# Residual load and row store moved ahead of the next input load, and router logits in PSUM bank 7, in a gated cross-attention and mixture-of-experts kernel

## The edit

In each round SyncE issues the load of `xres` and the store of `x1` behind their own wait for the projection banks and ahead of the wait for the normalisation and the load of `xin`. The router's logits are written to PSUM bank 7 instead of bank 3: there they follow the second transpose of `x2` and come before the last score transpose of the next round's second half.

```diff
@@ FEW_ROUND
-                (("score", 1, 2), 5), (("inv", 1), 1), (("x2t", 0), 4), (("x2t", 1), 7), (("score", 1, 3), 6), (("logits",), 3),
+                (("score", 1, 2), 5), (("inv", 1), 1), (("x2t", 0), 4), (("x2t", 1), 7), (("score", 1, 3), 6), (("logits",), 7),
                 (("max",), 5)])
@@ block.sync
             def few_body(b, w):
                 wait_reg(sp, full[w.bank(("st", 1, 3))], w.before(("st", 1, 3)) + 1)
                 few_keys(b + 1)
-                load_x(b + 3, x_row(b, 3))
                 if has(b, -1):
                     for i in range(2):
                         wait_reg(sp, free[w.bank(("proj", i))], w.before(("proj", i)) + 1)
                     load_xres(b)
                     store_x1(b - 1)
+                load_x(b + 3, x_row(b, 3))
```

## The computation

```python
x = x + tanh(g_xattn[0]) * xattn(layernorm(x), ctx, ctx, mask, ...)   # softmax(q k^T / 4, masked) v, then wo, bo
x = x + tanh(g_ffn[0]) * ffn(layernorm(x), router_w, router_b, expert_up, expert_down)

def ffn(x, ...):
    logits = x_flat @ router_w + router_b
    top_w, top_idx = top_k(softmax(logits), 2)
    comb = sum(top_w[..., None] * one_hot(top_idx, 8), axis=1)
    for e in range(8):
        h = gelu(x_flat @ expert_up[e].T, approximate=False)
        output = output + comb[:, e:e + 1] * (h @ expert_down[e].T)
```

## Baseline

| | before |
|---|---|
| median time | 708.58 us |
| profiled execution, time | 711.91 us |
| profiled execution, span | 710.1 us |
| mean granted TensorE clock | 0.966 |
| TensorE busy | 640.4 us (90%) |
| VectorE busy | 412.3 us (58%) |
| ScalarE busy | 348.8 us (49%) |
| GpSimd busy | 223.8 us (32%) |
| `xres` load, issue to landing | 5.2 us (median of 7) |

### One profiled run, no edit

How to read it: one execution, slowest core, us unless ns; L and a number is a source line. 1 busy time by engine, 2 the same in 40 slices (tenths; PEclk the granted TensorE clock), 3 DMA queues, 4 the chain that set the end, 5 groups by cost and what they waited for, 6 DMA issues and landing times.

```text
span 710.1 us, 15340 instructions
## 1 busy us (share of the span) xinstructions
PE 640.4 (90%) x5119; PEld 578.7 (81%) x5120; DVE 412.3 (58%) x1024; ACT 348.8 (49%) x625; POOL 223.8 (32%) x180
## 2 busy tenths in 40 slices
PE   2688999989899676799999999999999999999993
PEld 1556667666566476799999999999999999999993
DVE  5757988889889887545436363363363363333331
ACT  4346747546565523554436363554363454444440
POOL 2500032424424427772313131313232222223231
PEclk9989999989999887999999999999999999999997
DMA  7441323324236216476325353335262323232232
GB/s 238 123 160 33 108 56 124 123 69 148 83 105 193 78 67 218 125 212 177 54 42 154 63 156 58 45 65 145 46 163 47 46 46 46 47 45 50 42 53 23
DMA packets 74255, 68.81 MB, mean 97 GB/s; under 512 B 27120, under 2 KB 68592, under 8 KB 74224
## 3 DMA queue, kind: packets, MB, share of 16 engines
q1 hardware_dynamic: 51616, 33.97, 17.1%
q0 software_dynamic: 14736, 21.90, 16.1%
q10 hardware_dynamic: 7872, 12.58, 5.3%
HBM read 39.85 MB, written 25.56 MB: 92 GB/s over the span
## 4 chain that ended last, share of the span: by engine, by line
PE 65%; DVE 17%; issue 7%; POOL 4%; ACT 3%; DMA 2%; DVEq 1%; POOLq 0%; SPq 0%; ACTq 0%
PE ps L837 61%; DVE st L1352 2%; DVE MX L1687 2%; PE ps L1277 2%; PE ps L899 2%; POOL routed L2047 2%; DMA raw<-in_mask 1%; DVE OT_r L1715 1%; DVE lg L1536 1%; POOL out_rows L2056 1%; DVE x L1724 1%; POOL routed L1995 1%; ACT xn L539 1%; ACT prob L686 1%; DVE mv L1355 1%
## 5 line engine op out<-in xcount | busy, mean ns | idle before, releaser
L837 PE MATMUL ps<-dn_r,hr_r 128*128 128x256 f32 x1728 | 222.5, 281 | 0.0
L837 PE MATMUL ps<-xet_r,up_r 128*128 128x256 f32 x1728 | 215.0, 281 | 5.4 <-issue 4.9
L837 PEld LDWEIGHTS ps<-xet_r,up_r 128*128 128x128 f32 x1728 | 207.2, 191 | 7.2 <-issue 6.7
L837 PEld LDWEIGHTS ps<-dn_r,hr_r 128*128 128x128 f32 x1728 | 209.5, 188 | 0.0
L2105 POOL DMA_INDIRECT out_rows<-ye,meta x68 | 106.9, 1572 | 280.6 <-DVE ye L1928 261.0
L1868 DVE TENSOR_TENSOR hr_r<-hf,hr_r 128x512 fp32r<-128x512 f32 x144 | 99.6, 692 | 157.1 <-ACT hf L790 157.0
L789 ACT ACTIVATE hr_r<-ps 128x512 fp32r<-128x512 f32 x144 | 86.6, 601 | 192.6 <-PE ps L837 192.5
L790 ACT ACTIVATE hf<-ps 128x512 f32<-128x512 f32 x144 | 86.2, 599 | 0.0
L1995 POOL DMA_INDIRECT routed<-pay,slot_i x56 | 54.4, 971 | 66.3 <-DVEq L1588 51.1
L1928 DVE TENSOR_SCALAR ye<-ps,meta 128x256 f32<-128x256 f32 x68 | 29.8, 480 | 53.2 <-PE ps L837 49.7
L837 PE MATMUL ps<-KD_r,qb_r 128*128 128x512 f32 x192 | 53.1, 416 | 5.0 <-issue 2.9
(11 more groups left out here) (186 smaller groups left out, 664.4 us busy)
## 6 DMA issues: line engine op xcount, KB each, us to landing
xe<-routed SPq DMA_DIRECT2D x35, 265.0 KB, 2.8
up_raw<-in_up ACTq DMA_DIRECT2D x6, 1024.0 KB, 6.2
dn_raw<-in_down ACTq DMA_DIRECT2D x6, 1024.0 KB, 8.8
xin<-in_x SPq DMA_DIRECT2D x10, 512.0 KB, 3.5
out_rows<-x SPq DMA_DIRECT2D x8, 512.0 KB, 6.0
xres<-in_x SPq DMA_DIRECT2D x7, 512.0 KB, 5.2
ctv_r<-ct_r SPq DMA_DIRECT2D x16, 128.0 KB
up_raw<-in_up SPq DMA_DIRECT2D x2, 1024.0 KB, 6.1
```

Source lines behind the costliest of these rows:

```text
L837: return pe.matmul(o, a, b_, start=start, stop=stop, skip_group_check=True)
```

## Measured

Change in run time: -0.59%.

The kernel after takes 705.13 us (median of 16 runs, 702.07 to 708.09), the kernel before, run beside it, 709.52 us (707.13 to 710.63): ratio 0.9941, 95% interval 0.9928 to 0.9954. It is 4.4 us faster; 7.5 us had been forecast.

What follows compares the result with a forecast made beforehand. VectorE was taken to set the pace in each attention round. Collisions of 9.9 us less 2.4 us for another engine gave 7.5 us, so 701.0 us, between 697.5 and 706.5.

Steps and rivals of the forecast that it cites:

- What the gain would be: In the attention rounds, GpSimd's bias addition moves off VectorE's two-SBUF-operand additions to about 166.5 to 169 us, beside PSUM reads; 7.5 us.
- The size of one collision: VectorE's six stretched additions at lines 1536 and 1715: 1.4 to 2.2 us each; 0.9 to 1.5 us back per round, 2 at line 1715.
- The sum over six rounds: Six stretched VectorE additions, about 9.9 us in all, less 2.4 us, give 7.5 us and an equally earlier expert stage.
- unlikely case for all rounds: Load and store delay scatters and context copies; bias addition lands on Newton steps; 2 us lost a round, about 712 us; slower 0.07.
- The 2.4 us for another engine: Taken off the 9.9 us of collisions in the six rounds, for what another engine then limits.
- The last round: The last round may keep a collision, since the last residual rows land earlier too.
- The store has slack: In the attention rounds, the store itself and the residual load have slack; no size given.
- the other side: The case for a slower kernel: load and store share DMA engines with scatters and context copies, delaying both; about 712 us, slower 0.07.
- The bank: Router's new bank removes the next round's first scores' wait for evacuation, 4.2 us over five rounds, overlapping with the collision loss.

## Looking back

### Why the prediction was right in direction and too high in size

- **What the gain would be.** The prediction said that GpSimd's bias addition on the residual rows stops VectorE's instructions with two SBUF operands (a short one at line 1536, a pair at line 1715), that the old place of the residual load put it onto them, and that the new place would put it beside instructions that read PSUM. That is the main cause of the measured 4.4 us (709.52 to 705.13 us): with both the earlier transfers and the new bank kept, and only the bias addition held until VectorE's pair at line 1715, the kernel took 711.88 us, 1.0019 of the kernel before (1.0001 to 1.0036), with the pair at 3.2 to 3.4 us in five rounds and 5.4 in the last instead of 1.28. And with the bias addition left out of the kernel before, in the old order, the rounds took 26.2 us (the first 25.2) instead of 26.9 to 29.1.
- **The size of one collision.** Right. In rounds 4 and 5 the round fell from 27.46 and 27.41 us to 26.30 and 26.24, 1.2 us each, where 0.9 to 1.5 had been said. The pair at line 1715 had been hit in rounds 1 and 3 only (3.09 and 3.44 us), the short instruction in the other four. In round 3 the round fell from 29.05 to 26.25 us; that is more than the 2 us said. There TensorE had also waited 1.8 us for the logits' bank and run at a mean 0.65 to 0.67 of its clock from 145 to 155 us.
- **The sum over six rounds: this is the step that failed.** The prediction took 9.9 us of collisions away from all six rounds, though it allowed one to stay in the last, and took off 2.4 us for what another engine would then limit. The place of the bias addition was worked out from a round in which eight scatters run ahead of it on GpSimd. Round 1 has no scatters: there the addition began as soon as the residual rows had landed, at 77.61 us, and hit a Newton step, one of the small instructions of the normalisation (2.29 us instead of 0.17). Round 1 became 0.7 us longer, 27.59 instead of 26.92 us, where a gain of 2 us had been counted. The prediction named this landing place, but only as part of its unlikely case for all rounds. Round 2 gained nothing either, for a wait that is told below.
- **The 2.4 us for another engine.** No run shows this term. The stretches before sum to 11.7 us, seven of them (the last round has two; the 9.9 us counted one), and with the bias addition left out of the kernel before the rounds were 11.3 us shorter. What was missing in its place were the two collisions that moved (2.1 and 2.2 us) and the late scattered rows of round 2 (1.6 us).
- **The last round.** Forecast rightly: the last residual rows land earlier, so that their bias addition hits the pair at line 1715 (3.47 us). One collision of two was left, and the round gained 1.4 us. With GpSimd made to wait until VectorE was past the Newton steps, and in the last batch past the projection banks, the rounds summed to 156.90 us instead of 161.77, and the kernel took 704.07 us, 0.990 of before (0.9868 to 0.9931).
- **The store has slack, as the prediction said; but its new place does not come free.** 512 KB of load and 512 KB of store now run while GpSimd's scatters do (DMA share 1.08 and 0.81 in two windows of 2 us, 0.27 and 0.36 before). The scattered rows landed late, ScalarE waited 2.00 us for them in round 2, and that round lost 0.25 us where 0.9 to 1.5 had been counted. With the store alone put back behind the input load the waits were 0.17 us at most, round 2 took 26.23 us instead of 27.83, and the kernel took 703.99 us, 0.9907 of before (0.9883 to 0.9931; the kernel after has 0.9928 to 0.9954). How long the wait is varies, though: in two other kernels with the same early store, which only hold the bias addition back, it was 0.79 and 0.29 us at most. The prediction had named this delay too, on the other side only.
- **The bank.** The prediction counted it as overlapping with the collisions and gave it no term; it read TensorE's wait as 4.2 us over five rounds, but 3.7 of it lay in the two rounds where the pair at line 1715 was stretched. With the logits in bank 7 and the old order the kernel took 0.9981 of before (0.9965 to 0.9998), with the new order and the old bank 0.998 (0.9963 to 0.9997), with both 0.9941 (0.9928 to 0.9954): in the new order the bank is part of the gain. The traces show it where a stretched pair holds up the evacuation of the logits. In the old order, beside a pair of 3.4 to 3.5 us, TensorE waited 1.80 us with bank 3 and 0.39 with bank 7, and the round took 29.05 and 28.01 us. In the last round of the new order it waited 1.80 us with bank 3 and ran at 1.2 GHz for some 6 us, and the round took 30.5 us; with bank 7 it waited 0.20 us, the clock was low for about 3 us, and the round took 27.6. Of these 2.9 us up to 1.4 can be ScalarE's longer wait for scattered rows (1.67 against 0.25 us). Over the whole stage these waits were 5.5 us with the old bank and 2.7 with the new one, and no run shows why. These are single traces, and the share of the bank in the 4.4 us stays open.

In the profiled executions the six rounds gave 5.62 us (167.39 to 161.77), where 7.5 had been said. Where the rest went, by rounds: 1 and 2 lost 0.9 us together instead of gaining about 3; 3 to 5 gained 5.1; the last gained 1.4. The ledger closes: undisturbed rounds sum to 156.1 us, the two stretched instructions of the kernel after add 2.1 and 2.2 us, the round with the long wait for scattered rows 1.6, together 162.0. Outside the rounds the two executions differ too, and no run shows why: the profile after started its rounds 2.2 us earlier, ahead of anything that the change touches, and needed 2.3 us more behind them (474.7 against 472.4 us), with a mean granted clock of 0.80 instead of 0.84 in the 75 us behind the rounds. The step from 5.62 us in the rounds to 4.4 us in the medians is not explained further; the 16 executions of the kernel after alone spread over 6 us.

The Trainium skill, in "SBUF — State Buffer", section "Who interferes with whom", says that a VectorE instruction with two SBUF inputs contends with a GpSimd instruction that reads SBUF and that one with at most one SBUF input, outside certain modes, does not. The traces agree: 0.19 became 1.6 us at line 1536, two SBUF operands, and `VD<-ps,counted_slot,bvv`, one of whose two tensor operands is in PSUM, took 0.70 us for two beside the bias addition, as elsewhere.

The Trainium skill, in "TensorE: Matmul & The Clock Gate", section "What's actually happening", gives TensorE two clock levels by how busy it has been. The trace agrees: in the last round of the kernel with the new order and the old bank, the granted clock fell to 0.50 of full speed while TensorE stood still for 1.80 us, and came back to 1.00 after some 6 us, by 236 us.

### What to carry to other kernels

A load that is moved in a queue moves the compute instruction that it releases; look at what runs on the neighbour engine at the new time, in every round, and above all in the first and last, where other work ahead of it is missing. Where GpSimd reads SBUF, hold it with a wait until VectorE is at instructions that read PSUM: a semaphore on a PSUM bank did that here and took the six rounds from 161.77 to 156.90 us. A wait that the profile puts down to one line can move to the next group of the same engine instead of ending: look at the rows of matmuls and of weight loads both. A store without a deadline belongs where the DMA engines are idle, not beside scatters that someone waits for.

### What the runs showed of the hardware that was not expected

- The stretches of VectorE's instructions cost the rounds, in sum, nearly their full length. In the kernel before they sum to 11.7 us (1.8, 1.6, 2.2, 1.4, 1.4 and, in the last round, 1.5 and 1.8), and with the bias addition left out the rounds are 11.3 us shorter.
- Two additions of GpSimd in a row hold VectorE through both: with both bias additions of the last round falling on line 1715 the pair took 5.50 us in the kernel with the new bank alone and 5.38 us in the one with the bias addition held until that pair, instead of 1.28.
- VectorE's two-operand steps run at full speed while GpSimd issues scatters: in the kernel after line 1371 took 0.17 us at 160.12 us, inside the scatter that ran from 160.07 to 161.03 us. Only the bias addition stopped them.
- With 1 MB of queue traffic beside the scatters ScalarE waited for their rows up to 2.0 us in some rounds, although GpSimd issued them at the same pace (one each 1.26 to 1.33 us) before and after; with 512 KB beside them 0.17 us at most.
